# A graph layer on one core: the left score parts of twelve token blocks by way of device memory

### What does this kernel compute?

```python
def layer(x, adj, W_sa, a_sa, W_gcnb, b_gcnb, Wa, ba, Wb, bb):  # x 2048x256, adj 2048x2048 of 0 and 1
    h0 = maximum(layernorm(x), 0)
    h = h0 @ W_sa
    s_left, s_right = h @ a_sa[0, :256], h @ a_sa[0, 256:]
    scores = s_left[:, None] + s_right[None, :]
    e = where(adj != 0, exp(-leaky_relu(scores, 0.01)), 0.0)
    x_a = (e / (sum(e, axis=1, keepdims=True) + 1e-05)) @ h
    x_b = adj @ (h0 @ W_gcnb) + b_gcnb
    attn_a = sigmoid(concatenate([adj @ h0, h0], 1) @ Wa.T + ba)
    attn_b = sigmoid(concatenate([adj @ h0, h0], 1) @ Wb.T + bb)
    return x + sigmoid(attn_a * x_a + attn_b * x_b)
```

### Which lines change?

The last twelve transposes on TensorE and three copies on ScalarE are gone. ScalarE instead issues a store of column LEFT of blocks 4 to 7, and later of blocks 8 to 15, word by word to a row in device memory, and then for each run a load that repeats that row on all partitions of `left_all`. The scale 1/LIFT moves from the copy to the weights, as one more small VectorE operation.

```diff
+        ROWS_BY_DMA = [range(GROUP, 2 * GROUP), range(2 * GROUP, JB)]
+        left_row = nc.dram_tensor("left_row", (N,), f32, kind="Internal").ap()
...
-            def take_left(g):
-                act.wait_ge(left_spread, g + 1)
-                nc.scalar.activation(left_all[:, g * GW:(g + 1) * GW], spread_out[g][:, :], ACT.Copy,
-                                     scale=1.0 / LIFT).then_inc(left_ready, 1)
+            def take_left():
+                act.wait_ge(left_spread, 1)
+                nc.scalar.activation(left_all[:, 0:GW], spread_out[:, :], ACT.Copy).then_inc(left_ready, 1)
+
+            def store_row(i):
+                blocks = ROWS_BY_DMA[i]
+                act.wait_ge(own_ready, blocks.stop)
+                with nc.allow_non_contiguous_dma(reason="a column of each partition becomes a row"):
+                    act.dma_start(left_row[blocks.start * P:blocks.stop * P].rearrange("(j p) -> p j", p=P),
+                                  own[:, blocks.start:blocks.stop, LEFT]).then_inc(row_stored[i], 16)
+
+            def spread_row(i):
+                tokens = slice(ROWS_BY_DMA[i].start * P, ROWS_BY_DMA[i].stop * P)
+                act.wait_ge(row_stored[i], 16)
+                act.dma_start(left_all[:, tokens], left_row[tokens].unsqueeze(0).broadcast_to([P, len(ROWS_BY_DMA[i]) * P])
+                              ).then_inc(row_spread[i], 16)
...
             leak(2)
+            store_row(0)
             h_high(10, 11)
...
             exponentials(5)
+            spread_row(0)
             h_high(12, 13)
...
             leak(8)
-            for g in range(1, GROUPS):
-                take_left(g)
+            store_row(1)
             for n in range(6, ALL):
...
+                if n == TILES + TILES - 1:
+                    spread_row(1)
...
                 if t == 0:
-                    dve.wait_ge(left_ready, s * ROWS // GW + 1)
+                    if s * ROWS < GW:
+                        dve.wait_ge(left_ready, 1)
+                    else:
+                        dve.wait_ge(row_spread[0 if s * ROWS < 2 * GW else 1], 16)
...
-            nc.vector.tensor_copy(w_cat[:, :, SELF + LEFT:CAT],
-                                  small_out[:, 16:16 + 2 * DC].rearrange("p (c k) -> p c k", c=DC)
-                                  ).then_inc(w_cols_ready, 1)
+            heads = small_out[:, 16:16 + 2 * DC].rearrange("p (c k) -> p c k", c=DC)
+
+            nc.vector.tensor_scalar(w_cat[:, :, SELF + LEFT:SELF + RIGHT], heads[:, :, 0:1], 1.0 / LIFT, None, ALU.mult)
+            nc.vector.tensor_copy(w_cat[:, :, SELF + RIGHT:CAT], heads[:, :, 1:2]).then_inc(w_cols_ready, 1)
...
             sum_tile(6)
-            for g in range(1, GROUPS):
-                spread_left(g)
             for n in range(7, ALL - CLOSING):
```

More of the change, by code:

```diff
@@ L129, in graph_layer @@
         hnT_out = [bank[4:6], bank[6:8], bank[4:6], bank[4:6], bank[2:4]]
-        spread_out = [bank[6], bank[0], bank[1], bank[2]]
+        spread_out = bank[6]
         w_saT_out = bank[2]
@@ L173, in graph_layer @@
         left_spread = sem("left_spread")
+        row_stored = [sem(f"row_stored{i}") for i in range(2)]
+        row_spread = [sem(f"row_spread{i}") for i in range(2)]
         left_ready = sem("left_ready")
@@ L517, in _ @@
             h_high(4)
-            take_left(0)
+            take_left()
             h_high(5, 6, 7)
@@ L894, in g_products, with spread_left @@
                     product(unit(j, 1), part_of(j), CAT, tokens_of(j), (w_cat_hi, w_cat_lo), (w_cat_lo_ready, 2))
[L896 to L905, removed]
+            def spread_left():
+                pe.wait_ge(own_ready, GROUP)
+                pe.wait_ge(hnT_lo_ready, DC * 2)
+                for j in range(GROUP):
+                    last = nc.tensor.transpose(spread_out[:, j * P:(j + 1) * P],
                                                own[:, j, LEFT:LEFT + 1].broadcast_to([P, P]), ident[:, :])
@@ L913, in wait_accumulators @@
                 elif s == 1:
-                    pe.wait_ge(left_ready, GROUPS)
+                    pe.wait_ge(left_ready, 1)
                     pe.wait_ge(unit_hi_taken, UNITS)
@@ L981, in _ @@
             h_products(4)
-            spread_left(0)
+            spread_left()
             h_products(5, 6, 7)
```

### What does the profiler show before the change?

How to read it: one execution, slowest core, us unless ns; L and a number is a source line. 1 busy time by engine, 2 the same in 40 slices (tenths; PEclk the granted TensorE clock), 3 DMA queues, 4 the chain that set the end, 5 groups by cost and what they waited for, 6 DMA issues and landing times.

```text
span 200.4 us, 4534 instructions
## 1 busy us (share of the span) xinstructions
PE 190.9 (95%) x1549; PEld 187.9 (94%) x1549; DVE 168.9 (84%) x318; ACT 155.9 (78%) x352; POOL 100.4 (50%) x141
## 2 busy tenths in 40 slices
PE   6979889999999999999999999999999999999991
PEld 6879869999998999999999999999999999999990
DVE  2798787996745989989998999899989998999662
ACT  2578499798769997699869986996899599799310
POOL 2666979911312209812972496069407820981500
PEclk9999999999999999999999999999999999999998
DMA  6996999893941953699379929963993562100011
GB/s 177 336 139 98 119 140 139 136 160 64 137 72 34 150 105 82 95 132 160 92 108 131 180 61 122 189 109 73 138 199 68 105 105 56 42 14 3 0 52 52
DMA packets 43486, 21.92 MB, mean 109 GB/s; under 512 B 34620, under 2 KB 39368, under 8 KB 43464
## 3 DMA queue, kind: packets, MB, share of 16 engines
q1 hardware_dynamic: 39088, 13.24, 34.9%
q0 software_dynamic: 4352, 8.39, 29.7%
q10 hardware_dynamic: 24, 0.01, 0.0%
HBM read 19.54 MB, written 2.10 MB: 108 GB/s over the span
## 4 chain that ended last, share of the span: by engine, by line
PE 75%; ACT 7%; POOL 5%; issue 5%; DVE 3%; DMA 2%; SPq 0%; ACTq 0%; DVEq 0%; POOLq 0%
PE bank L951 15%; PE bank L953 15%; PE bank L952 14%; PE bank L938 14%; PE bank L937 14%; PE bank L876 3%; POOL xn L324 3%; DMA w_sa_sb<-in_L_gnn_W_sa_dram 2%; ACT score L470 2%; ACT h_hi L447 1%; ACT g_hi L457 1%; DVE h_lo L610 1%; DVE e_lo L639 1%; ACT score L480 1%; POOL w_sa_lo L349 1%
## 5 line engine op out<-in xcount | busy, mean ns | idle before, releaser
L951 PE MATMUL bank<-h_hi,e_hi 128*128 128x258 f32 x256 | 72.8, 284 | 0.7 <-DVE e_lo L639 0.7
L953 PE MATMUL bank<-h_hi,e_lo 128*128 128x258 f32 x256 | 72.3, 282 | 0.0
L952 PE MATMUL bank<-h_lo,e_hi 128*128 128x256 f32 x256 | 71.9, 281 | 0.0
L470 ACT ACTIVATE score<-score,own 128x256 f32<-128x256 f32 x128 | 58.0, 502 | 17.3 <-DVE score L631 16.7
L639 DVE TENSOR_TENSOR e_lo<-score,e_hi 128x512 fp32r<-128x512 f32 x64 | 57.1, 894 | 13.5 <-ACT score L480 13.4
L361 POOL CAST adjT<-adj_turned 128x512 fp32r<-128x512 bf16 x64 | 51.7, 828 | 32.9 <-PE bank L953 31.7
L631 DVE SCALAR_TENSOR_TENSOR score<-adj_turned,left_all 128x512 f32<-128x512 bf16 x64 | 66.0, 1032 | 0.4 <-DMA adj_turned<-adj_cast 0.4
L937 PE MATMUL bank<-g_hi,adjT 128*128 128x258 f32 x256 | 64.2, 283 | 0.0
L938 PE MATMUL bank<-g_lo,adjT 128*128 128x258 f32 x256 | 64.2, 283 | 0.0
L951 PEld LDWEIGHTS bank<-h_hi,e_hi 128*128 128x128 f32 x256 | 48.3, 189 | 1.1 <-DVE e_lo L639 1.1
L952 PEld LDWEIGHTS bank<-h_lo,e_hi 128*128 128x128 f32 x256 | 48.5, 190 | 0.0
(11 more groups left out here) (76 smaller groups left out, 190.7 us busy)
## 6 DMA issues: line engine op xcount, KB each, us to landing
adj_cast<-in_adj_dram POOLq DMA_DIRECT2D x16, 512.0 KB, 6.4
out_dram<-y SPq DMA_DIRECT2D x7, 256.0 KB, 2.1
x_sb<-in_x_dram SPq DMA_DIRECT2D x3, 512.0 KB, 7.1
x_sb<-in_x_dram SPq DMA_DIRECT2D x2, 256.0 KB, 2.9
adj_turned<-adj_cast SPq DMA_TRANSPOSE x32, 4.5
w_sa_sb<-in_L_gnn_W_sa_dram SPq DMA_DIRECT2D x1, 256.0 KB, 4.5
w_cat<-in_L_gnn_W_gcnb_dram SPq DMA_DIRECT2D x1, 256.0 KB, 4.8
out_dram<-y SPq DMA_DIRECT2D x2, 128.0 KB, 1.7
```

What stands on the lines that cost most here:

```text
L470: last = nc.scalar.activation(score[:, n % SCORE_RING, b, :], score[:, n % SCORE_RING, b, :], ACT.Prelu, bias=own[:, j, RIGHT:RIGHT + 1], ...
L951: nc.tensor.matmul(acc[:, 0:SUM], hi, h_hi[:, j, :], start=j == 0, stop=False)
L952: nc.tensor.matmul(acc[:, 0:D], hi, h_lo[:, j, :], start=False, stop=False)
L953: last = nc.tensor.matmul(acc[:, 0:SUM], lo, h_hi[:, j, :], start=False, stop=j == JB - 1)
```

### How fast was the old version?

| | |
|---|---|
| median of 3 runs | 201.34 us (201.11 to 201.73) |
| profiled execution | 202.18 us, span 200.4 us |
| TensorE matmul | 190.9 us busy, 95% |
| VectorE | 168.9 us, 84% |
| ScalarE | 155.9 us, 78% |
| GpSimd | 100.4 us, 50% |
| granted TensorE clock | 0.996 of full speed |

### What was expected?

TensorE, busy for all of 100 to 150 us, was taken to bound the kernel, so earlier delays reach the end. 1.23 + 0.38 + 0.19 = 1.8 us gained, 0.1 us added: 201.34 - 1.8 + 0.1 = 199.6 us, range 199.1 to 200.8.

### Did it help?

Change in run time: -0.77%.

The changed kernel takes 199.86 us in the median of 21 runs, the kernel before 201.54 us in the median of as many: 1.68 us less. The ratio is 0.9923 (95% interval 0.9899 to 0.9946), so 0.8% faster, 1.55 us of 201.54. All runs of the changed kernel but one lie between 199.06 and 201.65 us. The ratio leaves out runs more than 1.5% above the fastest of their kernel: 208.7 us after and 205.9 us before.

What follows compares the result with a forecast made beforehand.

Steps and rivals of the forecast that it cites:

- The transposes' share: TensorE between tiles 6 and 7: twelve transposes hold the matmul stream from 57.36 to 58.59 us; removing them gives 1.23 us.
- the restart: TensorE's pipeline restarts, 0.36 and 0.39 us instead of 0.28: another 0.19 us gained.
- The wait for the low part of tile 8: TensorE stands idle 0.38 us before it can use VectorE's low part of tile 8; this goes too.
- That both had to go together: With the copies gone ScalarE goes on some 2 us sooner, against 1.23 us on TensorE, so the 0.38 us goes too.
- ScalarE's restart: Without the copies ScalarE goes on at about 57.4 us, when tile 9's argument is there, some 2 us sooner.
- The DMA issues: Four issues added on ScalarE, 0.88 us each on SyncE; the second run's store lies in time ScalarE would wait anyway.
- The rows' arrival: The rows land long before the third and fifth block read them.
- The second small operation at the start: A second small operation on the weights at the kernel's start may cost 0.1 us.
- The way to the other side: Store holds ScalarE over 4 us, or first run lands late; tile 8's low part later, 202.3 us; chance of slower 0.08.

### Why was the prediction right, and where it missed?

**The cause.** The kernel became 1.68 us faster (201.54 to 199.86 us) because TensorE, which in the changed kernel is busy without a gap from 57 us to the last matmul, lost two delays at the head of this stretch. From the end of tile 6 to the last matmul it took 138.37 us before and 136.43 us after, 1.94 us less. With the twelve transposes put back alone, nothing reading them, this stretch took 137.72 us (1.29 us more) and the kernel 200.94 us. In the kernel before, with ScalarE's three copies merely moved behind the leaky part of tile 9, it took 137.71 us (0.66 us less than before) and the kernel 200.65 us. 1.29 + 0.66 = 1.95 us: the two make up the whole.

**The transposes' share** was put at 1.23 us, by the distance from the first transpose to the next product, and it is that. Added to it is the restart, 0.06 to 0.08 us, since the second product comes 0.20 us behind the first instead of 0.12 us.

**The wait for the low part of tile 8** was put at 0.38 us, the idle time in TensorE's row, and a restart of 0.11 us. This term was too small. TensorE's rows of the kernel before:

```profile
61.90 0.28 PE L938 MATMUL bank<-g_lo,adjT 128*128 128x258 f32 x1
...
62.57 0.39 PE L951 MATMUL bank<-h_hi,e_hi 128*128 128x258 f32 x1 [0.38 <-DVE e_lo L639]
...
62.79 0.28 PE L952 MATMUL bank<-h_lo,e_hi 128*128 128x256 f32 x1
```

The distances of the starts are 0.67 and 0.22 us where 0.12 us is usual, so 0.55 us for the wait and 0.10 us for the restart behind it, 0.65 us in all. The idle time in the row, 0.38 us, leaves out part of that. 1.23 + 0.08 + 0.65 = 1.96 us against the 1.8 us forecast and 1.94 us measured.

**That both had to go together** was in the prediction, which set ScalarE's lead of 2 us against 1.23 us on TensorE, but it gave no size for one without the other. With only ScalarE's wait and copies put back into the changed kernel, TensorE waited 0.85 us and the stretch took 137.54 us, so taking out the transposes without the copies would have been worth 0.83 us, not 1.23 us. Before, the low part of tile 8 was ready 0.5 us after it was wanted; in that run, with TensorE earlier, it was 1.0 us late.

**ScalarE's restart** was put at 57.4 us, when VectorE's group of two arguments ends. This step failed: the group held the arguments of tiles 9 and 10, and the first of them is enough, at 56.6 us. ScalarE began the leaky part at 56.62 us, 2.8 us sooner than before, not 2. It cost the forecast nothing, as TensorE no longer waited either way: the low part was ready 1.27 us ahead.

**The DMA issues** were put at 0.88 us each on ScalarE, from a row of SyncE; the next load of the same kind on SyncE took 0.44 us. On ScalarE they took 0.33 to 0.41 us, and lay beside its work, not in it: the load's issue at 46.12 us ran while an exponential had begun at 46.11 us. The Trainium skill, page "DMA: Bandwidth & Descriptors", section "Anatomy of one DMA — SWDGE (gpsimd) path", has every semaphore wait of a DMA done by the issuing sequencer ahead of dispatch. No run here shows such a wait: the loads were issued 13 and 20 us after their stores, right behind ScalarE's work.

**The rows' arrival** was rightly put far ahead of their use: the two loads landed 3.2 and 4.3 us after their issues at 46.12 and 75.41 us, and VectorE first read the rows at 69.28 and 107.38 us.

**The second small operation at the start** was put at 0.1 us. It is not to be seen: the early transposes begin at 18.05 and 17.72 us in two profiles without it, and between 17.47 and 18.21 us in six with it.

**What was left out of the sum** is the traffic. With all four transfers taken out the kernel took 199.25 us, ratio 0.9879; two measurements of the changed kernel, on different chips, gave 199.86 and 199.38 us, ratios 0.9923 and 0.9881. So what the traffic costs the median is open, between nothing and 0.6 us. That the net gain forecast, 1.7 us, lies within 0.1 us of the 1.68 us of the medians is in part luck: the wait was put 0.16 us too low, the second operation's 0.1 us was not to be seen, and the same kernel, measured again, gained 2.28 us.

**The way to the other side** that the prediction named, a store that holds ScalarE for over 4 us or lands too late, was not met: the issues were short, and the low part of tile 8 was in time. What a larger dose showed is another way. With the first store issued three times, three of six runs took 204.16 us and more, and in the profile of the one of 206.56 us it was the adjacency that came late, by 5.9 us at one tile.

### What carries over to other kernels?

When one engine is full to the end, add up what delays it ahead of the full stretch, by the distance of the starts and not by the idle time alone; then redo the sum with each feeder's chain, because work on ScalarE, with 22% to spare, held the full TensorE for 1.1 us here. Before a detour is moved to another unit, try the order of the work on its own engine: 0.66 of the 1.94 us came from letting ScalarE do what was ready first. Transfers of single words are nearly free in time of issue (0.33 to 0.41 us), but make few of them: 512 words are 512 packets beside those of the large transfers, and three such stores in place of one went with runs of 204.16 us and more in three of six.

### What did the runs show of the hardware that was not expected?

A store of 512 single words disturbs the other queues far beyond its own time. Its packets are recorded at 9 ns each in the changed kernel, 4.5 us in all over 16 engines; but the packets of the adjacency's cast loads that begin from 32 to 40 us of the span, when the first store runs, take longer:

```
kernel                          mean ns   longest ns   (packets of queue q0, the cast loads)
before                              228          882
transfers left out                  228         1040
before, copies later                222          916
changed                             425         3598
changed, again                      436         3524
changed + transposes                372         2775
changed + ScalarE's detour         1052         7039
changed + two more first stores    1034         3762
```

These are from the records of single packets in the traces. The five kernels with the store are slower here than the three without, by a factor of 1.6 to 4.7; the one with the detour has a single first store, and its detour begins only at 57 us, so one store alone reaches both ends of this range. The Trainium skill, page "DMA: Bandwidth & Descriptors", section "Specifications", puts the least transfer for full rate at 512 bytes, with a read-modify-write below it. The trace agrees that words are dear, but the price is seen on the neighbours; how the chip does it these runs do not show.

In two profiles with transfers ScalarE stood still for something that the profile cannot name ("remote"), once 1.4 us at 43 us with its wait and copies (the detour) put back, once 1.9 us with the first store issued three times. From the waits of the run with the detour:

```profile
ACT own L462 <- remote: 1.4, 1, 1.4
```

In none of the three profiles without transfers does it occur, nor in the three others with one first store. TensorE then lost about 1.1 and 1.8 us, by the distance of its starts. By the semaphore events in the traces ScalarE waited for TensorE's event behind the projection of block 12. It is recorded at 44.57 and 45.81 us, 3.2 and 3.7 us after the start of the matmul that sets it; in the two profiles of the unaltered kernel it follows 0.3 and 0.5 us after. Why it comes late stays open.

The first matmul behind tile 6 starts anywhere from 56.44 to 57.45 us, and at 58.71 us with three stores. One part of this is VectorE's operations next to a run of four casts on GpSimd, about 35 us: one took 3.12 us in the kernel before and 2.22 us in the changed one, where 0.7 us is usual, and TensorE then waited 0.34 and 0.55 us. The Trainium skill, page "GPSIMD Engine Reference", section "Specifications", has GpSimd's SBUF interfaces shared with VectorE, with contention for VectorE's instructions that have two SBUF inputs. The trace agrees: both operations have two such inputs. Which operation falls into the run of casts is a matter of some tenths of a microsecond, so a single profile of this kernel does not resolve half a microsecond at its start.
